# GpSimd makes plain destination one-hots in a graph attention layer, and the attention weight multiplies the edge features

## The edit

VectorE no longer makes the weighted one-hots. GpSimd makes plain ones from the destinations, which need no attention weight, up to seven groups ahead; it first copies a block's 26 destination columns to a small tile. VectorE multiplies the edge features in place by the attention weight, with one operation for a group. TensorE's matmuls keep their shapes and their number.

```diff
--- before.py
+++ after.py
@@ -2724,7 +2724,8 @@
         logit = sb("logit", [P, RB, 4])
         att = sb("attention", [P, RB, 4])
         edge = sb("edge", [P, RB, 4, P])
-        weighted = sb("weighted_hot", [P, RB, 4, P])
+        hot = sb("dst_hot", [P, RB, 4, P])
+        own_dst = sb("own_dst", [P, 2, J])
         z_sb = sb("sums_turned", [P, 2, P])
         edge_ps = ctx.enter_context(nc.psum_tensor(f"e{l}_edge_ps", [P, 2, 4, 256], F32))
         z_ps, out_ps = ps("z_ps", 2), ps("out_ps", 2)
@@ -2735,7 +2736,10 @@
         scored_done = sem("scored")
         att_done = sem("attended")
         edge_done = sem("edge_taken")
-        hot_done = sem("hots_weighted")
+        hot_done = sem("hots_made")
+        hot_begun = sem("hots_begun")
+        dst_copied = sem("dst_copied")
+        scaled = sem("edges_weighted")
         z_done = sem("group_summed")
         z_taken = sem("sums_taken")
         out_done = sem("block_out")
@@ -2803,11 +2807,11 @@
                 n = b * Q + q
                 g_ring = (r * Q + q) % RB
                 pe.wait_ge(hot_done, n + 1)
-                pe.wait_ge(edge_done, n + 1)
+                pe.wait_ge(scaled, n + 1)
                 if q == 0:
                     since(pe, z_taken, b - 1)
                 for t in range(tiles_of(q)):
-                    mm = nc.tensor.matmul(z_ps[:, r, 0:P], edge[:, g_ring, t, :], weighted[:, g_ring, t, :],
+                    mm = nc.tensor.matmul(z_ps[:, r, 0:P], edge[:, g_ring, t, :], hot[:, g_ring, t, :],
                                           start=(q == 0 and t == 0), stop=(4 * q + t == J - 1))
                 mm.then_inc(z_done, 1)
 
@@ -2839,6 +2843,25 @@
             for q in range(Q - LAG, Q):
                 z(B - 1, 0, q)
             fold(B - 1, 0)
+
+        @block.gpsimd
+        def _(pool):
+            def make(b, r):
+                nc.gpsimd.tensor_copy(own_dst[:, r, :], g.dst_loc[:, bass.ds(b * J, J)]).then_inc(dst_copied, 1)
+                pool.wait_ge(dst_copied, b + 1)
+                pool.sem_inc(hot_begun, 1)
+                for q in range(Q):
+                    n = b * Q + q
+                    g_ring = (r * Q + q) % RB
+                    if not isinstance(n, int) or n >= RB:
+                        pool.wait_ge(z_done, n - RB + 1)
+                        pool.sem_inc(hot_begun, 1)
+                    for t in range(tiles_of(q)):
+                        ins = nc.gpsimd.tensor_scalar(hot[:, g_ring, t, :], g.iota_free[:, :], own_dst[:, r, 4 * q + t:4 * q + t + 1],
+                                                      None, ALU.is_equal)
+                    ins.then_inc(hot_done, 1)
+
+            every(pool, make)
 
         @block.scalar
         def _(act):
@@ -2887,13 +2910,10 @@
             def weigh(b, r, q):
                 n = b * Q + q
                 g_ring = (r * Q + q) % RB
+                k = tiles_of(q)
                 dve.wait_ge(att_done, n + 1)
-                since(dve, z_done, n - RB + 1)
-                for t in range(tiles_of(q)):
-                    tile = b * J + 4 * q + t
-                    ins = nc.vector.tensor_scalar(weighted[:, g_ring, t, :], g.iota_free[:, :], g.dst_loc[:, bass.ds(tile, 1)],
-                                                  att[:, g_ring, t:t + 1], ALU.is_equal, ALU.mult)
-                ins.then_inc(hot_done, 1)
+                nc.vector.tensor_tensor(edge[:, g_ring, 0:k, :], edge[:, g_ring, 0:k, :],
+                                        att[:, g_ring, 0:k].unsqueeze(2).broadcast_to([P, k, P]), ALU.mult).then_inc(scaled, 1)
 
             def take(b, r):
                 dve.wait_ge(out_done, b + 1)
```

## What the kernel has to compute

```python
for l in range(3):
    h_in = h
    hx = h @ W_node[l]
    ef = relu(edge_attr @ W_e1[l] + b_e1[l]) @ W_e2[l] + b_e2[l]
    xi = hx[dst]
    xj = hx[src]
    att_in = concatenate([xi, xj, edge_attr], axis=-1)
    a = sigmoid(relu(att_in @ Wa1[l] + ba1[l]) @ Wa2[l] + ba2[l])
    msg = a * (xj + ef)
    out = segment_sum(msg, dst, num_segments=n) + bias[l]
    out = layer_norm(out, ln_g[l], ln_b[l])
    ...
    h = out + h_in
```

## Baseline

| | before |
|---|---|
| median of three runs | 3274.36 us (3270.06 to 3276.17) |
| the profiled execution, its own time | 3272.23 us |
| its span | 3270.6 us |
| TensorE busy in the span | 2545.3 us (78%) |
| VectorE busy | 2039.5 us (62%) |
| ScalarE busy | 864.5 us (26%) |
| GpSimd busy | 430.4 us (13%) |
| the edge loops' one-hots run | from 1567.7 to 2893.3 us, in three stretches |

### Profiler output for the unedited kernel

One profiled execution on the slowest core, in us unless ns is written; L12 is line 12 of the kernel. 1 busy time (PEld: TensorE's weight loads), 2 busy tenths in 40 slices (PEclk: granted clock), 3 DMA queues, 4 the chain that ended last, 5 costly groups with the idle time before them and its releaser, 6 DMA issues. The chain is left out here.

```text
span 3270.6 us, 82581 instructions
## 1 busy us (share of the span) xinstructions
PE 2545.3 (78%) x32124; PEld 2249.2 (69%) x32125; DVE 2039.5 (62%) x4786; ACT 864.5 (26%) x2461; POOL 430.4 (13%) x423
## 2 busy tenths in 40 slices
PE   2011688886999999565899986999978999947996
PEld 2011688886999999323899984999966999933445
DVE  6899899996444443224677774777774777760002
ACT  0000588883000000002333332333323333310001
POOL 0177777740000000000000000000000000000000
PEclk9999999998999999785999996999987999979996
DMA  1244466662000000660333311333312333329771
GB/s 46 100 153 154 140 227 226 226 229 98 2 2 2 2 2 2 255 267 14 144 118 124 136 72 48 120 130 130 118 48 78 135 120 118 121 89 429 304 297 59
DMA packets 119320, 415.68 MB, mean 127 GB/s; under 512 B 32503, under 2 KB 57908, under 8 KB 96308
## 3 DMA queue, kind: packets, MB, share of 16 engines
q1 hardware_dynamic: 51796, 322.07, 26.0%
q10 hardware_dynamic: 54000, 89.32, 7.6%
q0 software_dynamic: 13312, 1.30, 0.5%
HBM read 318.82 MB, written 93.79 MB: 126 GB/s over the span
## 5 line engine op out<-in xcount | busy, mean ns | idle before, releaser
L2810 PE MATMUL e_z_ps<-e_weighted_hot,e_edge 128*128 128x128 f32 x3900 | 559.4, 285 | 52.5 <-DVE e_weighted_hot L2894 52.5
L2788 PE MATMUL e_edge_ps<-att_node_parts,e_hot_in 128*128 128x128 bf16 (+1 forms) x5850 | 542.3, 220 | 36.8 <-DMA e_attr_in<-attr_cols 36.8
L2894 DVE TENSOR_SCALAR e_weighted_hot<-iota_free,att_dst_loc,e_attention 128x128 f32<-128x128 f32 x1950 | 542.5, 340 | 0.5 <-ACT e_attention L2855 0.4
L2810 PEld LDWEIGHTS e_z_ps<-e_weighted_hot,e_edge 128*128 128x128 f32 x3900 | 475.6, 191 | 83.5 <-DVE e_weighted_hot L2894 79.2
L2791 PE MATMUL e_edge_ps<-att_node_parts,e_hot_in 128*128 (+1 forms) x5850 | 491.4, 194 | 0.0
L2047 POOL DMA_INDIRECT bucket_slots<-sent_rec,sent_index x416 | 426.5, 1025 | 270.9 <-DVE sent_index L2099 144.4
L2788 PEld LDWEIGHTS e_edge_ps<-att_node_parts,e_hot_in 128*128 128x128 bf16 x5850 | 398.0, 99 | 42.5 <-DMA e_attr_in<-attr_cols 37.3
L2852 ACT COPY e_edge<-e_edge_ps 128x256 f32<-128x256 f32 (+1 forms) x525 | 187.4, 357 | 766.5 <-DVE e_scored L2880 683.2
L2880 DVE SCALAR_TENSOR_TENSOR e_scored<-e_edge_ps,att_wa 128x256 f32<-128x256 f32 (+1 forms) x525 | 211.5, 403 | 237.5 <-PE e_edge_ps L2795 232.9
L2791 PEld LDWEIGHTS e_edge_ps<-att_node_parts,e_hot_in 128*128 128x128 bf16 x5850 | 358.3, 98 | 0.0
L2335 PE MATMUL chip_hop_ps<-fast_parts_even,counts_on_chip 128*128 128x192 bf16 x3125 | 266.5, 250 | 35.9 <-DVE fast_parts_even L2353 25.7
(11 more groups left out here) (273 smaller groups left out, 3151.8 us busy)
## 6 DMA issues: line engine op xcount, KB each, us to landing
e_hot_in<-hot_rows SPq DMA_DIRECT2D x75, 1664.0 KB, 6.5
by_norm_rows<-weight_rows SPq DMA_DIRECT2D x57, 1600.0 KB, 21.0
by_weight_rows<-weight_rows SPq DMA_DIRECT2D x25, 1600.0 KB, 28.5
hot_rows<-build_hot_out ACTq DMA_DIRECT2D x150, 256.0 KB
weight_rows<-build_w_out ACTq DMA_DIRECT2D x150, 256.0 KB
send_keys<-key_rows SPq DMA_DIRECT2D x16, 1664.0 KB
e_attr_in<-attr_cols SPq DMA_DIRECT2D x75, 224.0 KB, 6.8
bucket_slots<-sent_rec,sent_index POOLq DMA_INDIRECT x416
```

The costliest lines, as they stand in the source:

```text
L2788: nc.tensor.matmul(place[:, D:3 * D], hot_at(r, 0, j), of_src(k), start=(t % 2 == 0 and k == 0), stop=False, skip_group_check=True)
L2810: mm = nc.tensor.matmul(z_ps[:, r, 0:P], edge[:, g_ring, t, :], weighted[:, g_ring, t, :], start=(q == 0 and t == 0), stop=(4 * q + t == J ...
L2894: ins = nc.vector.tensor_scalar(weighted[:, g_ring, t, :], g.iota_free[:, :], g.dst_loc[:, bass.ds(tile, 1)], att[:, g_ring, t:t + 1], ALU ...
```

## Forecast, written ahead of the run

The prediction took TensorE to bound the edge loops, with GpSimd keeping up. It took 47 us of TensorE's waits for VectorE off the kernel before: 3274 - 47 = 3227 us, range 3205 to 3340.

## Measured

Run time went up by 4.3%.

The kernel after the change takes 3413.43 us (median of four runs, 3408.82 to 3416.7) against 3272.99 us before (also four runs): a ratio of 1.0428, 95% interval 1.041 to 1.0446. It is 140 us slower.

The account below looks back on a forecast made before the run.

Parts of the forecast that it names:

- What bounds the loop: Edge loops: TensorE sets the pace, busy 95.7 of 100 us; its waits for VectorE's weighted one-hots total 52.5 us.
- What the change gives back there: TensorE's sums in the edge loops: weights ready about 0.45 us earlier per group, at most 52.5 us back, 47 taken.
- What GpSimd can supply: GpSimd's 1950 one-hots in the edge loops: a compare of 0.3 to 0.45 us fits the 0.60 us per tile.
- the strongest way to be slower: GpSimd's compare in the edge loops, held up by VectorE's products, takes 0.70 us: 195 us more, 3469 us; slower 0.29.
- The smaller rival: VectorE's new product in the edge loops is itself held up; VectorE has over 20% idle for it; no own chance given.

## Looking back

### Why the prediction was wrong

What bounds the loop: right for the kernel before. TensorE was busy 95.7 of 100 us in the steady edge loop, and the only wait of its sums was for VectorE's weighted one-hots, 52.5 us over three layers.

What the change gives back there: right in kind and size. The forecast was 47 us from TensorE's wait, once VectorE does one product in place of four one-hots. The product of 128x512 was estimated at 0.65 us and took 0.68 us in the median case and 0.71 us on average; the 403 ns that the estimate started from is a mean of 128x256 and 128x128 operations, and the 128x256 ones alone take 423 ns. With GpSimd's one-hots at half the width, so that GpSimd keeps up (half of the destinations are then left out of the sums), the one execution measured took 3229.6 us, 42 us less than before. TensorE's block went from 15.6 to 15.05 us, and its matmuls waited 0.7 us in all for the product.

What GpSimd can supply: this step failed. The prediction priced GpSimd's compare of 128x128, which makes one tile's one-hots, at 0.3 to 0.45 us from an iota of 233 ns. It judged that this fits under the 0.60 us that TensorE leaves per tile, and put nothing into its sum for what VectorE's products would add. Undisturbed it takes 0.60 us, of which about 0.28 us are fixed and 2.5 ns go to each column. Without the product beside it a block of 26 took GpSimd 15.5 us, against TensorE's 15.0. That costs little by itself, since GpSimd starts each layer ahead (3236.3 us with the product left out, against 3229.6 with fast one-hots), but it leaves no slack, so what holds a compare up is paid as soon as the head start is used up. Both terms had to be off: the half-width compares, 0.435 us undisturbed and so inside the forecast range, were held up too, to 0.51 us on average, and TensorE's matmuls waited for them 0.6 us in all. An iota reads no tensor; it was the wrong row to price a compare by. The Trainium skill (GPSIMD Engine Reference, Engine selection) calls one-input operations on GpSimd roughly line-rate. The measurement differs: VectorE's compare and multiply of 128x128 took 340 ns in this case, GpSimd's compare 597 ns.

The main cause of the measured outcome is GpSimd's one-hots, slowed by VectorE's new product. Compares that overlap no product take 597 ns, those that overlap one 776 ns, the mean is 682 ns, and in the steady loop GpSimd needs 18.0 us for a block that TensorE could do in 15.0 and took 15.6 for before. GpSimd is busy 98 of 100 us and TensorE's matmuls wait 132.3 us for it. With the same product made as four operations with the weight as a scalar per partition, so that each has one SBUF tensor input, the compares took 621 ns and the kernel 3277.9 us: 135 of the 140 us came back with no work removed. With the product left out it took 3236.3 us and the compares 600 ns. Of the 42 us between these two, 26 do not look like GpSimd's: they fall in the first 14 blocks of each layer, where its one-hots are still ahead and TensorE's sums follow closely on VectorE's four operations. The Trainium skill (GPSIMD Engine Reference, Specifications) states that GpSimd's SBUF interfaces are shared with VectorE and contended by VectorE instructions with two SBUF inputs. The trace agrees: the mean compare took 682 ns beside the two-input product, 621 ns beside the one-input form, and 600 ns without a product.

This outcome stood in the prediction as the strongest way to be slower, at 0.70 us a compare and 3469 us, and slower had a chance of 0.29. The compare came out at 0.69 in the steady loop, but the 0.70 was worked out from no row, so that it lies so near is luck. Two things were off. The chance was too low, since the price of a compare rested on an operation of another kind and the contention was left without a price. And the time was too high by 56 us. It charged 0.1 us for each of the 1950 tiles, but GpSimd goes ahead by up to seven groups at the start of a layer (in the first one it starts at 1557 us, and the first gathered group is scored at 1566.5 us). So the first five blocks of a layer take 15.3 us and not 18.0, which is worth about 40 us over three layers. And at 0.69 us against 0.60 the charge is 0.09, not 0.1, another 20 us.

The smaller rival, that the product would itself be held up, hardly showed: a product of 128x512 took 708 ns on average, against 682 ns beside the half-width compares and 698 ns where GpSimd made 20 of a block's 26 one-hots.

With GpSimd making 20 of the 26 one-hots of a block and VectorE six, and the two-input product kept, the kernel took 3248.0 us, 0.74% faster than before. So the change's idea held; its division of the work did not.

The records show how the product holds a compare up: it goes first, and the compare finishes behind it. Of the 445 compares that took over 647 ns, 383 ended 464 to 474 ns after the end of a product, however long they had been held; those with 600 ns or more of product beside them took 1122 ns, 525 more than alone.

Not settled: whether the product's two SBUF tensor inputs are the whole reason. VectorE's score, a single operation of 423 ns with one input in SBUF, left the compares at 601 ns, so length alone is not the reason; but no run keeps two SBUF tensor inputs without the broadcast of the weight.

### What to carry to other kernels

Work moved to an idle engine "off the path" joins the path as soon as it takes longer than the pacing engine's period, so divide the period by the operations in it (here 0.60 us a tile) and ask for a price of the very operation on that engine; if no row has it, the chance should say so. Before giving GpSimd a stream of small SBUF operations, look at what VectorE does beside it: here one with two SBUF tensor inputs slowed GpSimd, and the same arithmetic with a scalar per partition hardly did. Look also at what the replacement puts on the way to the pacing engine: with those four operations TensorE took about 0.6 us more a block than with none, although GpSimd was ahead. Where a helper engine is a sixth too slow, it can be enough to give it three quarters of the stream: here that turned a loss of 4.3% into a gain of 0.7%.

### What the runs showed of the hardware that was not expected

GpSimd's compare of fp32 against a scalar per partition costs 595 ns for 128 columns and 435 ns for 64, both undisturbed. VectorE's product with two SBUF inputs (708 ns for 128x512) lengthened the compares that it met from 597 to 776 ns on average, while it was itself only 26 ns longer than beside the half-width compares. A compare well under way was not lengthened (597 ns, with a product that began 200 to 550 ns into it); the next one waited and ended 464 to 474 ns after the product's end in 383 of 445 cases. Four one-input products in its place, 82.1 us of VectorE time in 200 us instead of 52.3, left the compares at 621 ns.
